# An attention and expert kernel on eight cores: the first up projection of a tile moved ahead of the tile's turn

### What does this kernel compute?

```python
x = x + xattn(layernorm(x), ctx)   # 64 x 64 tokens, H = 256, 16 heads of 128, 8 groups
x = x + moe(layernorm(x))

# xattn: q, k, v, qx from fp8-rounded inputs (one input scale per column), kx, vx from ctx;
# layernorm of each head of q, k, qx, kx; two softmax attentions; both outputs
# are concatenated, rounded to fp8 and projected to 256 columns.

def moe(x):                        # 8 experts of 176 columns, top 2, and a shared one of 352
    scores = softmax(x @ gate_w.T)
    topk_w, topk_idx = top_k(scores, 2)
    topk_w = topk_w / sum(topk_w)
    h, g = x @ w1[e], x @ w3[e]    # for every expert e
    y_all[e] = (silu(h) * g) @ w2[e]
    y = sum over the two chosen experts of y_all * topk_w
    return y + silu(x @ sw1) * (x @ sw3) @ sw2
```

### What does the change do?

The tables for tiles 0 and 1 and for tile 2 move every up projection, its tanh and most gatings to the place before. Unit 0 gets a place at the end of step 3 of the tile behind (written as step -1, "late"): on TensorE behind the output projection and ahead of the next tile's projections. Three more things are changed. ScalarE, in step 0 of tiles that have no expert work beside them, now does exponential and values' eviction before the scalings of `cat`. The split of input TX on VectorE moves from the end of step 0 into step 1, behind the shifted scores. The 0/1 matrix `expert_rows` is made of one memset and nine DMAs of a row of ones, not of two selections on GpSimd.

```diff
-UP_AT = {(0, "mid"): (0,), (1, "early"): (1,), (1, "mid"): (2,), (1, "late"): (3,), (2, "early"): (4,), (2, "mid"): (5,),
-         (3, "early"): (6,)}
+UP_AT = {(-1, "late"): (0,), (0, "mid"): (1,), (1, "early"): (2,), (1, "mid"): (3,), (1, "late"): (4,), (2, "early"): (5,),
+         (2, "mid"): (6,)}
+GATE_AT = {(0, "early"): (0,), (0, "mid"): (1,), (1, "early"): (2,), (1, "mid"): (3,), (1, "late"): (4,), (2, "early"): (5,),
+           (2, "mid"): (6,)}
-UP_AT_DRAIN = {(0, "mid"): (0,), (0, "late"): (1,), (1, "fill"): (2,), (1, "mid"): (3,), (1, "late"): (4,), (2, "early"): (5,), (2, "late"): (6,)}
-GATE_AT_DRAIN = {(0, "mid"): (0,), (1, "early"): (1,), (1, "mid"): (2,), (1, "late"): (3,), (2, "early"): (4,), (3, "early"): (5, 6)}
-TANH_AT_DRAIN = {(0, "mid"): (0,), (1, "early"): (1,), (1, "mid"): (2,), (1, "late"): (3,), (2, "early"): (4,), (2, "mid"): (5,), (3, "early"): (6,)}
+UP_AT_DRAIN = {(-1, "late"): (0,), (0, "mid"): (1,), (0, "late"): (2,), (1, "fill"): (3,), (1, "mid"): (4,), (1, "late"): (5,),
+               (2, "early"): (6,)}
+GATE_AT_DRAIN = {(0, "early"): (0,), (0, "mid"): (1,), (1, "early"): (2,), (1, "mid"): (3,), (1, "late"): (4,), (2, "early"): (5,),
+                 (3, "early"): (6,)}
+TANH_AT_DRAIN = {(-1, "late"): (0,), (0, "mid"): (1,), (1, "early"): (2,), (1, "mid"): (3,), (1, "late"): (4,), (2, "early"): (5,),
+                 (2, "mid"): (6,)}
...
         def gates(f, j, place):
-            return (GATE_AT_LAST if last_tile(f) else GATE_AT_DRAIN if in_drain(f) else UP_AT).get((j, place), ())
+            return (GATE_AT_LAST if last_tile(f) else GATE_AT_DRAIN if in_drain(f) else GATE_AT).get((j, place), ())
...   SyncE
+            sp.wait_ge(pad_zeroed, 4)
+            for e in range(NE):
+                sp.dma_start(expert_rows[e:e + 1, I * e:I * e + I], ones_row[e:e + 1, :]).then_inc(band_made, 16)
             residual(1)
-            sp.wait_ge(band_made, 1)
+            sp.wait_ge(band_made, 16 * NE)
...   GpSimd
-                if (t, j) == (0, 0):
-                    expert_band()
...   ScalarE
-                if j == 0:
+                routed = ffn(t - 2) and j == 0
+                if routed:
                     scale_cat(0)
                     scale_cat(1)
...
-                if j > 0:
+                if not routed:
                     tanh("mid")
                     evac_values()
                     scale_cat(0)
...
-                if j > 0:
+                if not routed:
                     scale_cat(1)
...
                 tanh("late")
+                if j == 3:
+                    tanh("late", t - 1, -1)
...   VectorE
-            dve.memset(expert_rows[0:32, :], 1.0).then_inc(pad_zeroed, 1)
+            dve.memset(expert_rows[0:32, :], 0.0).then_inc(pad_zeroed, 1)
+            dve.memset(ones_row[:, :], 1.0).then_inc(pad_zeroed, 1)
...
-                    xhi, xlo = split_input(xx_step, t, (TX,))
...
+                if has(t) and j == 1:
+                    yhi, ylo = split_input(xx_step, t, (TX,))
...
                 xpull()
-                xhi()
-                xlo()
...   TensorE
-                def up(u):
-                    fu = t - 2
+                def up(fu, u):
...
                 if (t, j) == (1, 3):
                     pe.wait_ge(s_wg, 16)
+                    pe.wait_ge(s_up, 32)
+                    pe.wait_ge(pad_zeroed, 4)
...
                 feed("late")
+                if j == 3:
+                    for u in ups(t - 1, -1, "late"):
+                        up(t - 1, u)
```

More of the change, by code:

```diff
@@ L103, in bass_xattn_moe @@
         expert_rows = sb("expert_rows", [P, 2 * NU * P], BF16)
+        ones_row = sb("ones_row", [NE, I], BF16)
         tri = sb("tri", [P, E, E])
@@ L400, in _ @@
             identity(ident)
[L403 to L409, removed]
             def setup_later(t, j):
@@ L600, in scale_cat, with tanh @@
                     last.then_inc(cat_scaled, 1)
-                def tanh(place):
-                    f = t - 2
+                def tanh(place, f=t - 2, j=j):
                     for u in tanhs(f, j, place):
@@ L873, in scaled_input @@
                     return last
-                xclip = xbinade = xmagic = xpush = xpull = xhi = xlo = nothing
+                xclip = xbinade = xmagic = xpush = xpull = nothing
                 def first_inputs():
@@ L921, in rank_before @@
                     if due:
-                        dve.wait_ge(const_step, 11)
+                        dve.wait_ge(const_step, 10)
                         dve.wait_ge(gate_step, by(17, t - 2, 7))
@@ L1277, in feed @@
                     for u in ups(t - 2, j, place):
-                        up(u)
+                        up(t - 2, u)
                     for u in downs(t - 2, j, place):
@@ L1285, in step @@
                     pe.wait_ge(s_wg, 16)
+                    pe.wait_ge(s_up, 32)
+                    pe.wait_ge(pad_zeroed, 4)
                 if (t, j) == (2, 0):
-                    pe.wait_ge(s_up, 32)
-                    pe.wait_ge(const_step, 11)
-                    pe.wait_ge(pad_zeroed, 3)
+                    pe.wait_ge(const_step, 10)
                     pe.wait_ge(bands_copied, 48)
```

### Where does the old version spend its time?

One profiled execution on the slowest core, in us unless ns is written; L12 is line 12 of the kernel. 1 busy time (PEld: TensorE's weight loads), 2 busy tenths in 40 slices (PEclk: granted clock), 3 DMA queues, 4 the chain that ended last, 5 costly groups with the idle time before them and its releaser, 6 DMA issues.

```text
span 289.1 us, 6284 instructions; the slowest of 8 cores (286.9 to 289.1 us)
## 1 busy us (share of the span) xinstructions
PE 250.5 (87%) x2071; PEld 184.1 (64%) x2071; DVE 226.6 (78%) x737; ACT 171.4 (59%) x406; POOL 164.1 (57%) x335
## 2 busy tenths in 40 slices
PE   1276899868869987999999989998999979999996
PEld 1023554545535564768678766777776759998995
DVE  5977569998988899988687989997758787686441
ACT  2125488596668957693855767865729486521420
POOL 6529979489385946764838174927575371323141
PEclk9997599999979997999999999999999999999999
DMA  4999999970000130000000001000000000000000
GB/s 70 175 201 225 288 312 215 272 130 2 0 0 2 40 67 0 2 1 2 0 3 0 20 1 39 0 2 2 3 0 18 2 18 2 2 2 2 7 14 18
DMA packets 6576, 15.63 MB, mean 54 GB/s; under 512 B 1104, under 2 KB 3248, under 8 KB 6416
## 3 DMA queue, kind: packets, MB, share of 16 engines
q0 software_dynamic: 2304, 5.24, 11.6%
q1 hardware_dynamic: 4240, 9.98, 11.4%
HBM read 19.60 MB, written 0.52 MB: 70 GB/s over the span
## 4 chain that ended last, share of the span: by engine, by line
PE 53%; DVE 26%; ACT 10%; POOL 5%; issue 5%; DMA 1%; DVEq 0%; ACTq 0%; POOLq 0%
PE bank L1240 14%; PE bank L1193 7%; PE bank L1252 7%; PE bank L1202 6%; DVE stats L825 5%; PE bank L1321 5%; PE bank L1165 4%; PE bank L1214 4%; ACT qkT L560 3%; DVE rsum L1059 2%; ACT cat L598 2%; DVE xp L771 2%; PE bank L1365 2%; ACT raw L697 2%; PE bank L1123 2%
## 5 line engine op out<-in xcount | busy, mean ns | idle before, releaser
L1202 PE MATMUL bank<-w_attn,xp 128*128 128x512 f16 x192 | 54.9, 415 | 10.6 <-DVE xp L771 9.6
L1240 PE MATMUL bank<-xnT,w_up 128*128 128x128 f32 x448 | 55.3, 278 | 1.4 <-DVE gu L868 1.4
L465 POOL TENSOR_TENSOR act_ff<-gu,combs 128x256 f32<-128x256 f32 x28 | 21.2, 759 | 61.1 <-DVE gu L868 49.5
L1240 PEld LDWEIGHTS bank<-xnT,w_up 128*128 128x128 f32 x448 | 52.3, 192 | 3.2 <-DVE gu L868 2.2
L825 DVE BATCH_NORM_STATS2 stats<-raw 128x6 f32<-128x128 f32 x192 | 41.0, 277 | 3.5 <-ACT raw L568 3.2
L598 ACT ACTIVATE cat<-bank,inv_smooth 128x128 bf16<-128x128 f32 x128 | 35.7, 382 | 6.4 <-PE bank L1214 6.4
L1165 PEld LDWEIGHTS bank<-ident,raw 128*128 128x128 f32 x192 | 23.8, 147 | 24.5 <-DVE raw L835 8.4
L560 ACT ACTIVATE qkT<-bank,vec,ln_scale 128x512 f32<-128x512 f32 x48 | 37.9, 791 | 0.7 <-PE bank L1165 0.5
L1165 PE MATMUL bank<-ident,raw 128*128 128x128 f32 x192 | 31.0, 286 | 7.8 <-DVE raw L835 4.2
L1202 PEld LDWEIGHTS bank<-w_attn,xp 128*128 128x128 f16 x192 | 18.4, 104 | 28.9 <-issue 14.8
L568 ACT ACTIVATE raw<-bank 128x512 f32<-128x512 f32 x48 | 29.1, 606 | 12.7 <-PE bank L1202 10.4
(11 more groups left out here) (130 smaller groups left out, 451.7 us busy)
## 6 DMA issues: line engine op xcount, KB each, us to landing
w_attn<-in_w_blocks POOLq DMA_DIRECT2D x12, 256.0 KB, 11.4
w_kv<-in_kv_blocks SPq DMA_DIRECT2D x4, 512.0 KB, 10.0
w_proj<-in_proj_blocks POOLq DMA_DIRECT2D x4, 512.0 KB, 13.5
w_up<-in_w1T SPq DMA_DIRECT2D x1, 1760.0 KB, 15.9
w_up<-in_w3T SPq DMA_DIRECT2D x1, 1760.0 KB, 24.0
w_down<-in_w SPq DMA_DIRECT2D x1, 1664.0 KB, 28.4
xin<-in_x SPq DMA_DIRECT2D x4, 128.0 KB, 5.4
cin<-in_cond SPq DMA_DIRECT2D x4, 128.0 KB, 5.6
```

The source lines that it names most:

```text
L1202: last = nc.tensor.matmul(dst, xp[:, ty, part, c, :], w_attn[:, i, c, :], start=(c == 0 and part == 0), stop=(c == KC - 1 and part == 1))
L1240: last = nc.tensor.matmul(dst, w_up[:, w, c, at:at + P], xnT[:, fu % 2, c, :], start=(c == 0), stop=(c == KC - 1))
```

### How long did it take before?

| | before |
|---|---|
| median of 3 runs | 290.04 us (290.04 to 290.49) |
| profiled execution, its own time | 290.9 us |
| its span on the slowest core | 289.1 us (other cores 286.9 to 287.7) |
| TensorE matmul busy | 250.5 us, 87% |
| VectorE busy | 226.6 us, 78% |
| ScalarE busy | 171.4 us, 59% |
| GpSimd busy | 164.1 us, 57% |
| TensorE's idle time before the projections (L1202), for the split inputs of L771 | 9.6 us in 5 waits |

### What did the forecast say?

The prediction took TensorE to bound the kernel from 120 us on, so only idle gaps could yield time. It summed 1.5 + 0.7 + 0.3 + 1.2 + 0.1 = 3.8 us, hence 286.2 us, range 283.5 to 289.3.

### Did it help?

New time over old: 0.9862, so faster.

The changed kernel takes 286.14 us (median of 4 runs, 285.25 to 287.07) against 290.04 us before (290.03 to 290.49): ratio 0.9862, 95% interval 0.9828 to 0.9896, so 3.9 us off, with 3.0 to 5.0 us inside the interval. The forecast was 286.2 us. Times, ratios and medians leave out the few executions in which the cores of one die were granted a much lower clock and ran slow.

A forecast was written before the change was run, and what follows sets the result against it.

The forecast's parts named there:

- 2.5 us for the turns of the tiles: Turns between tiles: the moved first up projection fills TensorE's idle gaps, gaining 1.5, 0.7 and 0.3 us.
- 1.2 us for tile 1: Tile 1: reordering ScalarE and VectorE shortens two TensorE waits by 0.9 and 1.0 us, of which 1.2 us survives.
- 0.1 us for the expert matrix: Expert matrix: dropping GpSimd's two band selections and adding small DMAs should be near nothing, 0.1 us.
- It fills the gap: First turn, 1.83 us idle: the 2.05 us up projection fills it, holding the next projection up some 0.3 us; gain 1.5.
- the later turns: The turn one tile later has less idle, the third no projections behind it: gains of 0.7 and 0.3 us.
- these 1.9 us: Tile 1: 0.9 us off the second projection's wait for the values' eviction, 1.0 off the output projection's for shifted scores.
- The split of input TX: Tile 1, VectorE: the last input's split, 0.46 and 0.65 us, moves behind the shifted scores, gaining 1.0 us.
- The output projection's wait of 2.47 us: Tile 1: TensorE waits for shifted scores that VectorE reaches late; moving the split takes 1.0 us off.
- The way to the slower side: First step of three tiles: gating ahead of the row maximum costs 0.8 us each, giving 291.4 us; chance of slower 0.11.

### Why the forecast time was right and its shares were not

The main cause of the gain is the order of work on VectorE and ScalarE, not the gap on TensorE at the turn of a tile, which the first up projection now fills. The two side changes alone (the split of one input moved behind the shifted scores, and exponential and eviction ahead of the scalings), which let these engines deliver scores and values sooner, make the kernel 0.81% faster (ratio 0.9919, 0.9899 to 0.9939), 2.35 us of 3.9 us. The earlier up projections alone give 0.33% (0.9967, 0.9954 to 0.9981), 0.96 us; taken out of the changed kernel they cost 0.55%, about 1.6 us. The span of the typical core, which drops of the granted clock on single cores touch less, went down by 5.45 us: 2.95 for the two side changes, 1.0 for making the 0/1 expert matrix with DMAs and not on GpSimd, 1.5 for the up projections.

The prediction summed 2.5 us for the turns of the tiles, 1.2 us for tile 1 and 0.1 us for the expert matrix. The sum, 3.8 us, met the measured 3.9 us by luck: the first term was too large and the other two too small. Point by point:

- "It fills the gap ... a gain of 1.5", with 0.7 and 0.3 us for the later turns: the step that failed. The mechanism was seen as told: the 1.83 us of idle time before the next tile's projections vanished, and the up projection of 2.05 us stood in it. But filling a gap is a gain only if the place that the filler left closes up. With unit 0 alone moved, the kernel took 289.85 us against 290.08 us in the same session (ratio 0.9994, 0.9984 to 1.0004): where the unit had been, TensorE now waited 1.55 us for the routing weights that VectorE hands over, 3.2 us in three such waits, none before. The unit had been a filler already. Only with all the later units and their gatings moved up behind it did 0.96 us come out.
- Tile 1, "of these 1.9 us I expect 1.2 to survive, since VectorE is nearly full there and its total stays": mis-sized by half, and for the wrong reason: VectorE's total did stay, and its order still paid. In tile 1 the stretch shortened by 2.3 us, more than the 1.9 us read from its two waits. In the whole kernel the input split moved by itself gave 2.06 us (1.5 to 2.6), ScalarE's order by itself 1.3 us (0.8 to 1.8), both together 2.35 us.
- The split of input TX was priced in tile 1 alone. It stands in each tile, and in tiles 2 and 3 TensorE's busy share of 28 to 29 us in 30 made it look free. With the split alone moved, TensorE's output projections come 1.3 us earlier by the middle of tile 2 and 1.9 us by the middle of tile 3; 1.1 us of that came from tile 1. Before, the chain of waits ran through VectorE behind the turn to tile 3:

```profile
188.10 1.02 DVE xq L796
189.13 0.02 issue
189.15 0.78 DVE xp L763 x2
...
190.22 0.34 DVE xp L771
190.57 0.40 DVE xres L1103
```

  The split is the rows with `xp`; the statistics of the next step and through them its scores came behind. The Trainium skill, Perfetto Trace Analysis, section Optimization Strategy, says that a kernel may have several regimes whose most-contended engine changes. Here this holds inside one tile: from 120 to 240 us TensorE is the busiest over each 30 us (28.4 to 29.1), and still the chain runs through VectorE for some microseconds in between.
- The output projection's wait of 2.47 us: 1.0 was taken off it for the split, and with the split alone it fell to 1.29 us, by 1.18. With ScalarE's order changed too it is 0.90 us. This reading was right.
- The expert matrix, "near nothing, 0.1": mis-sized. The times do not show it (ratio 0.9917 with the DMAs, 0.9919 without, both with the two side changes), but the first output projection comes 0.6 to 0.7 us earlier with the DMAs and the typical core's span is 1.0 us shorter. GpSimd's selections, 1.67 us each, had held back the statistics of the next heads, which were ready at 29.29 us and taken up at 30.17.
- That the time fell by 3.9 us only, where the typical core gained 5.45, no term had. Before, the slowest core is 0.7 us behind the median core, after the change about 2 us. In the profile after, it is the one core on which the granted clock fell to half in the drain, behind an idle time of 0.95 us that moving the up projections opened there; it took 32.5 us from its 16th output projection to the end, the other seven 30.7 to 30.8.
- The way to the slower side, the first unit's gating ahead of the row maximum, did not bind. With the up projections alone moved, the output projection in the middle of tile 2 (the 7th of 16) starts 0.8 us late, having one up unit of 2.05 us more behind it, and the 9th, at the turn to tile 3, starts 0.6 us early.

What stays open is the exact share of the earlier up projections in the time: 0.96 us alone and about 1.6 us on top of the others overlap within their intervals. Nor was the change built without the new clock drop, so its price in the time is read from one core and not measured.

### What carries over to other kernels?

Moving independent work into an idle gap pays only what the place it came from does not give back, so read the waits at both ends: what stood behind the filler there, and when its input is ready. When an engine that is not the busiest one carries a chain for a few microseconds, take every operation off that stretch that is not needed until later, and put it where the engine waits for its own result to come back; in this kernel two such reorderings were worth 2.35 us, more than moving 21 large units gave by itself. When a filler is moved forward all along a kernel, look at the last place it leaves, too: there nothing moves up behind it. And a sum that meets the measured time does not show that its terms are right: only the parts alone did.

### What did the runs show of the hardware?

One thing had not been expected: the same VectorE operation on the same shape takes two to three and a half times as long in some places. The rounding's last step on one input (128x256, bf16) took 0.29 us in tile 1 and 1.01 us in tile 3:

```profile
73.81 0.29 DVE L796 TENSOR_TENSOR xq<-xs,xm 128x256 bf16<-128x256 bf16 x1
```

```profile
188.10 1.01 DVE L796 TENSOR_TENSOR xq<-xs,xm 128x256 bf16<-128x256 bf16 x1
```

GpSimd's timeline in tile 3 has an operation that starts before it and ends within 0.15 us of it:

```profile
187.90 1.07 POOL L517 TENSOR_TENSOR probs<-ex,rinv 128x512 f32<-128x512 f32 x1
188.93 0.77 POOL L465 TENSOR_TENSOR act_ff<-gu,combs 128x256 f32<-128x256 f32 x1
```

The first half of the split, 0.47 us in tile 3 where it stands now, took 0.77 us from 189.15 beside the second of these. The Trainium skill, SBUF — State Buffer, section Who interferes with whom, says that VectorE with two inputs in that memory and GpSimd reading it share a port, and that whoever comes first holds it to the end. The trace agrees in time for the first of these two pairs, in which VectorE has two inputs; no run took that GpSimd operation away, so there the cause is not shown.

For another operation the runs do show it. Before, the normalisation of one input on core 2 ran beside the second of GpSimd's selections for the expert matrix (28.51 to 30.18 us). The second row is from the changed kernel with the up projections put back, which has no selections:

```profile
29.21 1.12 DVE L1010 TENSOR_SCALAR zln<-xin,ln_mv,ln_r 128x256 f32<-128x256 f32 x1
```

```profile
28.64 0.40 DVE L1007 TENSOR_SCALAR zln<-xin,ln_mv,ln_r 128x256 f32<-128x256 f32 x1
```

It takes 0.40 us on all 16 cores of the two kernels without selections. In the kernel before it takes 0.90 to 1.13 us on the seven cores on which it starts 0.6 us or more ahead of the selection's end, and 0.41 us on core 0, where it starts 0.26 us ahead of it.

The second thing is the granted clock. It fell to half on some cores and not on others in the same execution, behind idle time of TensorE. At the first turn, before, the same projection on core 0 and on core 2:

```profile
110.53 1.87 PE L1202 MATMUL bank<-w_attn,xp 128*128 128x512 f16 x4 [1.83 <-DVE xp L771]
```

```profile
109.05 1.02 PE L1202 MATMUL bank<-w_attn,xp 128*128 128x512 f16 x4 [1.83 <-DVE xp L771]
```

From 108 to 112 us the clock is below 0.85 on 13 of the 40 cores of the five kernels that idle there, and 1.00 on all 24 of the three in which the first up projection stands in the gap. With the split alone, the two cores with such a drop took 198.7 and 199.1 us from the first to the 16th output projection, the other six 197.4 to 197.8. In the drain it is the other way round: none of the 48 cores of the other six kernels has a drop from 250 to 270 us, and 3 of the 16 cores have one in the two kernels with all up projections moved. After the change, the same down projection on core 7 and on core 0:

```profile
256.92 3.66 PE L1251 MATMUL bank<-w_down,act_ff 128*128 128x256 f32 x8
```

```profile
256.74 1.97 PE L1251 MATMUL bank<-w_down,act_ff 128*128 128x256 f32 x8
```
